# A causal mask in two half-width products, and another order of the diagonal products

**Trace summary.** One profiled execution on the slowest core, in us unless ns is written; L12 is line 12 of the kernel. 1 busy time (PEld: TensorE's weight loads), 2 busy tenths in 40 slices (PEclk: granted clock), 3 DMA queues, 4 the chain that ended last, 5 costly groups with the idle time before them and its releaser, 6 DMA issues. The chain is left out here.

```text
span 1125.3 us, 33123 instructions
## 1 busy us (share of the span) xinstructions
PE 1006.6 (89%) x10960; PEld 701.3 (62%) x10961; DVE 845.2 (75%) x2678; ACT 707.9 (63%) x1470; POOL 539.6 (48%) x561
## 2 busy tenths in 40 slices
PE   2988999999999999868989979999999999999980
PEld 0444555555555555434545548988999999888970
DVE  5677888888888888888888855567555556998545
ACT  1167778778777778646766755665555555555543
POOL 1124443344444443427888882334666653444333
PEclk9989999999999999979989978999999999999995
DMA  3933323342344323312524322112222223443116
GB/s 106 376 83 106 101 75 90 111 134 72 95 115 125 93 79 90 106 59 86 142 72 127 97 71 56 53 44 57 74 69 71 69 62 92 131 132 104 48 43 168
DMA packets 103559, 109.20 MB, mean 97 GB/s; under 512 B 15664, under 2 KB 84528, under 8 KB 103440
## 3 DMA queue, kind: packets, MB, share of 16 engines
q1 hardware_dynamic: 93840, 88.86, 27.7%
q0 software_dynamic: 8640, 17.97, 4.7%
q10 hardware_dynamic: 960, 0.79, 0.2%
HBM read 58.25 MB, written 44.33 MB: 91 GB/s over the span
## 5 line engine op out<-in xcount | busy, mean ns | idle before, releaser
L1044 ACT ACTIVATE probs<-t_bank 128x512 f32<-128x512 f32 x256 | 153.1, 598 | 155.2 <-PE t_bank L884 103.7
L1201 DVE TENSOR_REDUCE partial_max<-s_bank 128x4 f32<-128x512 f32 x256 | 176.5, 689 | 95.6 <-PE s_bank L890 93.4
L1521 POOL DMA_INDIRECT y_rows<-y_out,y_row x142 | 139.7, 984 | 184.3 <-ACT y_out L1659 173.3
L760 POOL TENSOR_SCALAR_AFFINE_SELECT probs<-probs 128x1024 f32<-128x1024 f32 x128 | 139.8, 1097 | 165.4 <-ACT probs L1044 164.9
L884 PE MATMUL t_bank<-arena 51*128 51x128 bf16 (+2 forms) x1792 | 206.8, 248 | 0.8 <-ACT probs L1044 0.7
L946 PE MATMUL c_bank<-probs,v_aug 128*32 128x128 f32 (+2 forms) x3584 | 186.3, 334 | 5.3 <-POOL probs L760 4.8
L1209 DVE TENSOR_REDUCE partial_max<-s_bank 128x4 f32<-128x512 f32 x256 | 174.3, 681 | 0.0
L1719 PEld LDWEIGHTS y_bank<-w,h_t 128*128 128x128 f32 x1136 | 147.4, 191 | 17.3 <-issue 6.0
L1702 PE MATMUL h_bank<-arena,x_in_t_upper 128*128 x426 | 157.1, 423 | 0.0
L1659 ACT ACTIVATE y_out<-y_bank,y_weight 128x128 f32<-128x128 f32 x142 | 52.2, 367 | 166.7 <-PE y_bank L1719 161.9
L1719 PE MATMUL y_bank<-w,h_t 128*128 x1136 | 150.4, 275 | 3.1 <-ACT h_t L1665 2.3
(11 more groups left out here) (165 smaller groups left out, 1849.9 us busy)
## 6 DMA issues: line engine op xcount, KB each, us to landing
parts<-part SPq DMA_DIRECT2D x96, 128.0 KB, 2.4
arena<-parts SPq DMA_DIRECT2D x128, 96.0 KB
x_in<-x_slots SPq DMA_DIRECT2D x142, 66.0 KB
x_slots<-probs SPq DMA_DIRECT2D x16, 528.0 KB, 6.4
arena<-parts SPq DMA_DIRECT2D x128, 64.0 KB
arena<-y_rows SPq DMA_DIRECT2D x20, 256.0 KB, 3.1
x_t<-in_x_t SPq DMA_DIRECT2D x16, 256.0 KB, 3.3
arena<-parts SPq DMA_DIRECT2D x128, 32.0 KB
```

The lines of the kernel that those rows point to most:

```text
L760: pool.affine_select(out=blocks, in_=blocks, compare_op=ALU.is_ge, fill=0.0, base=0, pattern=[[0, PAIR * NT], [1, P]], channel_multiplier= ...
L1044: act.activation(diagonal, t_bank[0][:], ACT.Exp, scale=SCALE).then_inc(t_taken[0], 1)
L1201: nc.vector.tensor_reduce(partial_max[:, half, at, DIAG_CELL::CELLS], s_bank[0][:].rearrange("p (n c) -> p n c", n=NT), AX.X, ALU.max).the ...
L1521: pool.indirect_dma_start(out=y_rows, out_offset=bass.IndirectOffsetOnAxis(ap=y_row[:, t.block(-3):t.block(-3) + 1], axis=0), in_=y_out[t. ...
```

**Timings so far.**

| what | value |
|---|---|
| time, median of 3 (lowest, highest) | 1129.6 us (1128.55, 1130.45) |
| profiled execution: its time, its span | 1127.2 us, 1125.3 us |
| mean granted TensorE clock | 0.958 |
| TensorE products busy | 1006.6 us, 89% of the span |
| TensorE weight loads busy | 701.3 us, 62% |
| VectorE busy | 845.2 us, 75% |
| ScalarE busy | 707.9 us, 63% |
| GpSimd busy | 539.6 us, 48% |

**Task.**

```python
scores = jnp.einsum('bhqd,bhkd->bhqk', q, k) / math.sqrt(hd)
causal = jnp.tril(jnp.ones((s, s), dtype=bool))
scores = jnp.where(causal[None, None], scores, jnp.asarray(-10000.0, scores.dtype))
probs = jax.nn.softmax(scores, axis=-1)
ctx = jnp.einsum('bhqk,bhkd->bhqd', probs, v).transpose(0, 2, 1, 3).reshape(b, s, d)
x = _layernorm(x + ctx @ Wo + bo)
h = jax.nn.silu(jnp.einsum('td,edf->tef', x, w1)) * jnp.einsum('td,edf->tef', x, w3)
out = jnp.einsum('ted,te->td', jnp.einsum('tef,efd->ted', h, w2), combine)
x = _layernorm(x + out)
```

**Patch.** The matrix `above` becomes two, one for each half of the queries of a block (columns of 64 in the stationary identity), each with its pattern in both halves of the rows. For each head two products with 64 rows (the head's own half) and 64 output partitions replace the one with 128 rows and 128 output partitions. The four diagonal products for probabilities are then issued together, and behind them the four for maxima, where before they alternated. GpSimd builds the new constants with four selections in place of one.

```diff
-    above = sb("above", [P, NT, P], BF16)
+    above = [sb(f"above{c}", [P, NT, P], BF16) for c in range(2)]
...
-        pool.affine_select(out=above[:], in_=above[:], compare_op=ALU.is_ge, fill=MASKED, base=0,
-                           pattern=[[0, NT], [-1, P]], channel_multiplier=1).then_inc(made, 1)
+        for c in range(2):
+            for side in range(2):
+                rows_of = above[c][SIDE * side:SIDE * (side + 1)]
+                pool.wait_ge(made, 9 + 2 * c + side)
+                pool.affine_select(out=rows_of, in_=rows_of, compare_op=ALU.is_ge, fill=MASKED, base=SIDE * c,
+                                   pattern=[[0, NT], [-1, P]], channel_multiplier=1).then_inc(made, 1)
...
-                pe.matmul(s_bank[0][:], ident16[:], above[:].rearrange("p n c -> p (n c)"), start=True, stop=False,
-                          skip_group_check=True)
+                side = slice(SIDE * (s % PAIR), SIDE * (s % PAIR + 1))
+                for c in range(2):
+                    pe.matmul(s_bank[0][SIDE * c:SIDE * (c + 1), :], ident16[side, side], above[c][side].rearrange("p n c -> p (n c)"),
+                              start=True, stop=False, skip_group_check=True)
...
-            for n in range(NT):
-                if here:
+            if there:
+                for n in range(NT):
+                    mm = product_t(t_bank[0], n * P, n, n, 1)
+                mm.then_inc(t_ready[0], 1)
+            if here:
+                for n in range(NT):
                     i = TILE_ORDER[n]
                     mm = pe.matmul(s_bank[0][:, n * P:(n + 1) * P], q[:, i * P:(i + 1) * P], k[:, i * P:(i + 1) * P],
                                    start=False, stop=(n == NT - 1), skip_group_check=True)
-                    if n == NT - 1:
-                        mm.then_inc(s_ready[0], 1)
-                if there:
-                    mm = product_t(t_bank[0], n * P, n, n, 1)
-                    if n == NT - 1:
-                        mm.then_inc(t_ready[0], 1)
+                mm.then_inc(s_ready[0], 1)
```

More of the change, by code:

```diff
@@ L742, in gpsimd @@
         pool.memset(ident16[:], 0.0).then_inc(made, 1)
-        pool.memset(above[:], 0.0).then_inc(made, 1)
+        for c in range(2):
+            pool.memset(above[c][:], 0.0).then_inc(made, 1)
         pool.memset(eps_col[:], EPS).then_inc(made, 1)
@@ L746, in gpsimd @@
         pool.memset(minus_one[:], -1.0).then_inc(made, 1)
-        pool.wait_ge(made, 6)
+        pool.wait_ge(made, 7)
         for tile in (ident, ident16):
@@ L783, in gpsimd @@
         pool.wait_ge(consts_loaded, 16 * len(CONSTS))
-        pool.wait_ge(made, 9)
+        pool.wait_ge(made, 13)
         turns(pool, B, body)
@@ L954, in body @@
             if not t.steady and t.c == 0:
-                pe.wait_ge(made, 9)
+                pe.wait_ge(made, 13)
                 pe.wait_ge(consts_loaded, 16 * len(CONSTS))
```

**Estimate beforehand.** TensorE was taken to bound the attention stage; diagonals run four after four would add 41 to 51 us, about 5 to 10 us of it hidden behind VectorE, giving 1129.6 + 40 = 1169.6 us, range 1124 to 1190.

**Outcome.** The kernel now needs 0.92% more time.

The change makes the kernel slower: 1139.75 us (1136.45 to 1143.85, 6 runs) against 1130.2 us (1128.55 to 1131.35, 6 runs) for the kernel before, a ratio of 1.0092 with a 95% interval of 1.0066 to 1.0118. The profiled execution took 1136.45 us, with a span of 1134.5 us and a granted TensorE clock of 0.963 against 0.958 before, so the clock does not explain the longer span of the profile. Of the six runs, three at a clock of 0.958 to 0.963 took 1136.45 to 1137.4 us and three at 0.954 to 0.956 took 1142.1 to 1143.85, so up to 3 us of the median's loss may be the clock's.

The account below looks back on a forecast made before the run.

Parts of the forecast that it names:

- The mask and the diagonals beside it: Attention, each head: the probabilities' 64x128 diagonals would not run beside the 64x64 mask, since a change of tiling mode drains TensorE.
- Four diagonals after four: Attention, each head: eight diagonals, side by side before, would run four after four, adding 0.16 to 0.20 us, 41 to 51 us for 256.
- The mask costs about what it did: Attention, each head: the mask in 64x64 tiles would take about its earlier time, 0.33 us from mask to diagonals.
- The way to the other side: Attention: if both tile shapes run together, the mask's 0.33 us shrinks to about 0.22, saving 28 us, near 1102 us; faster 0.21.

Follow-up runs that it names:

- the mask alone: The changed kernel with its diagonals alternating again as before, so only the mask's two 64x64 products remain: 1138.33 us against 1128.49 us, ratio 1.0092.

**Why the prediction had the direction and not the size.**

The forecast was 40 us more; it became about 9.5. The main cause of the loss is a switch of TensorE's tile shape that the change adds ahead of the mask: behind products of the full array, a mask of 64x64 tiles starts 0.09 us later than a full-array mask did. The weights of the full-array mask were loaded 0.11 us ahead of it, beside the last transposes; those of the 64x64 mask are loaded only at its own start. With the 64x64 mask only in the 9 of 16 steps where such products stand ahead, and the full-array mask in the others, the kernel took 1135.76 us against 1128.41, which is 7.35 of the 9.84 us that the mask alone cost; with the 64x64 mask only in the other steps it took 1131.15 us.

**The mask and the diagonals beside it: right.** The prediction held that products of 64x64 and of 64x128 tiles would not run together. After the change the first diagonal for probabilities starts 0.34 us after the mask, and those for maxima 0.01 us later. With one mask product of 64x128, the diagonals' own shape (which left half of the queries unmasked), the probabilities' diagonals started together with the mask and those for maxima 0.23 us after it, and the kernel took 1121.25 us against 1128.49. This is where the gain went that the change is laid out for: at a switch between the shapes the next products wait, also those for the half that the mask doesn't use. The Trainium skill, TensorEngine Tiling (Array Packing), Key Properties, says that a change of tiling mode drains TensorE; these starts agree. The traces show the loads and starts that wait, not the emptying itself.

**Four diagonals after four: wrong, and the step that failed.** The prediction took TensorE to run the diagonals in program order, so that those for maxima would wait for those for probabilities, "0.16 to 0.20 us a head, 41 to 51 us for 256". Of this the forecast's 40 us were made. In the trace after, the two fours start in turns 0.01 us apart and all eight take 0.23 to 0.25 us, where they took 0.23 to 0.24 before: neither half of the rows waits for the other. With the order changed alone the kernel took 1130.24 us against 1128.49, 0.18% with an interval from 0.02% to 0.34%. The term was nearly zero, at most 3.8 us.

**"The mask costs about what it did": wrong, and the loss itself.** The prediction looked at the one place where a switch of shape stood ahead of the mask before, behind 32-column context products, and that place did not change: the mask still starts 0.07 us before their modelled end. It did not look at the steps in which transposes and small projections of 128 rows and 128 columns come last. There a full-array mask followed as one more product of their own shape; a 64x64 mask waits (0.49 us from the first of four transposes became 0.58). In the trace of the change, the load of the mask's weights stands still without a releaser for 32.6 us instead of 18.5. The product count is not it: two full-array products in place of one took 1128.73 us, the same as before.

**What the sum keeps.** Over the whole trace 130 of the 256 masks directly follow a full-array product. After the change about 115 of them start 0.06 to 0.09 us later, some 10 us in all; the 14 behind the output projection start no later (0.36 us after its last product, 0.40 before). That is more than the 7.35 us that the run with these steps alone lost; how the rest was taken back was not separated. With the 64x64 mask only in the other steps a mask costs 2.74 / 112 = 0.024 us. Some 0.01 us of that is seen between the mask and the diagonals (0.32 us behind context before, 0.33 after the change); what makes up the remainder stays open.

**The way to the other side: mechanism right, condition not met.** The prediction said that shared use of the array would bring 1102 us. Where the shapes agree it brought 1121.25. From the mask to the 384-column product the trace of that kernel shows 0.45 us, where it was 0.55 before: 256 times 0.10 is 26 us, of which 7.2 arrived. The switch ahead of the mask takes its share (still 0.59 us behind the transposes), and VectorE, which was not made faster, a part of the rest: weight loads of the later products for maxima waited 14.1 us for its last reduction of a pair of heads, 10.5 before, and 5.5 us for the one ahead of that, none before. What each of the two takes was not separated.

**What to carry to other kernels.**

Count the switches of tile shape in TensorE's order, ahead of a product as well as behind it. Here a product with fewer columns than its neighbours gained nothing from the part of the array that it left free, since what was to run there had another tile shape, and it paid a switch that its larger form did not. Before splitting a product into quarters, look at what stands ahead of it in every step, not only in the one that comes to mind first.

**What the runs showed that was not expected.**

Products in different halves of TensorE's rows did not start in program order, though the description of the kernel says that TensorE takes its instructions in that order. With four for one half issued ahead of four for the other, they started as 1, 5, 2, 6 and so on, at 415.86, 415.87, 415.92 and 415.94 us. In the run with a 64x128 mask the 384-column product for probabilities started at 401.86 us, ahead of the one for maxima (402.01) that stands before it in the program:

```profile
401.86 0.33 PE L892 MATMUL t_bank<-arena 51*128 51x384 bf16 x1
```

The Trainium skill, TensorE: Matmul & The Clock Gate, The mechanism (Part 3), says that matmuls keep program order in start and end. The starts here differ from it, and the measurement decides.

A switch from the full array to a 64-row tile shape cost 0.09 us (0.58 against 0.49 us), whether the mask behind it had 64 or 128 columns.
